# Merged diagonal tiles, a feed-forward in two token groups, and more residual slots in an eight-core transformer kernel

### Which function is being tuned?

```python
# per core: x [2048, 1024]
# layer 0, attention: 16 heads of 64, 4 key heads, each head split in two halves of 32, causal
s1, s2 = (q1 @ k1.T) * 32**-0.5, (q2 @ k2.T) * 32**-0.5      # q, k after rotary embedding
y = (softmax(causal(s1)) - sigmoid(lam) * softmax(causal(s2))) @ v
x = x + (y / rms(y) * w) @ Wout.T
# layer 0, feed-forward in blockwise FP4 (blocks of 16: max, scale, round to a grid of 8 values)
n = layernorm(x)
h = silu(Q(n) @ Q(w_gate).T) * (Q(n) @ Q(w_up).T)            # 1024 -> 2816
x = x + Q(h) @ Q(w_down).T                                  # 2816 -> 1024
# layer 1: a linear attention (theta, phi, g), then two blocks of local attention and a gated
# feed-forward with gelu; the change does not touch them
```

### What does the change do?

It does five things. Attention: the diagonal tiles 3 and 1 of a unit are put in one step of full width, and tile 2 of two neighbouring heads in another, at the end of the unit; the steps fall from 640 to 544 with the same number of elements. Quantizer: the maximum of the next quantum is taken ahead of the rounding of the last, ScalarE's square is cut in halves, and the pace reaches 160 parts by the end of attention (156 before). Output projection: eight slots for x instead of four, two of them loaded during attention. Feed-forward: two groups of 1024 tokens, 12 weight loads instead of 24, four pairs of banks instead of two, and the down products in one block behind each group. The last layer norms follow the new order.

```diff
@@ -394,21 +401,24 @@
 def dve_q(k, q, m):
     n, part = m // 4, m % 4
     if part == 0 and n < NQ:
-        dve_qa(k, q, n)
-    elif part == 1 and n < NQ:
+        dve_qmax(k, q, n)
+    elif part == 1 and n:
+        dve_qt(k, q, n - 1)
+    elif part == 2 and n < NQ:
+        dve_qscale(k, q, n)
         dve_qy(k, q, n)
-    elif part == 2 and n:
-        dve_qt(k, q, n - 1)
     elif part == 3 and n:
         dve_qq(k, q, n - 1)
 
 
-def act_qs(k, q, n):
-    W = q_width(k, n)
-    k.se.wait_ge(q.y, n + 1)
-    if n >= 3:
-        k.se.wait_ge(q.tr[n % 3], 32 * (n // 3))
-    k.se.activation(k.QS2[:, n % 3, 0:W], k.QLD[:, n % 3, 0:W], AF.Square).then_inc(q.sq, 1)
+def act_qs(k, q, m):
+    n, half = m // 2, q_width(k, m // 2) // 2
+    cols = slice(half * (m % 2), half * (m % 2) + half)
+    if m % 2 == 0:
+        k.se.wait_ge(q.y, n + 1)
+        if n >= 3:
+            k.se.wait_ge(q.tr[n % 3], 32 * (n // 3))
+    k.se.activation(k.QS2[:, n % 3, cols], k.QLD[:, n % 3, cols], AF.Square).then_inc(q.sq, 1)
...
-def order0(c):
-    full, diag = list(range(4 * c)), [4 * c + 3, 4 * c + 2, 4 * c + 1, 4 * c]
-    if c == 0:
-        return diag[::-1]
-    out = []
-    for n, kt in enumerate(diag):
-        out += full[c * n:c * n + c] + [kt]
-    return out
+Step = namedtuple("Step", "c h n kind kt")
+
+
+def unit0(c, h):
+    kinds = [("full", kt) for kt in range(4 * c)] + [("d0", 4 * c), ("d31", 4 * c + 3)]
+    return kinds + [("d2", 4 * c + 2)] if h % 2 == 0 else kinds
 
 
 def steps0():
-    out = []
-    for c in range(4):
-        for h in range(16):
-            for n, kt in enumerate(order0(c)):
-                out.append((c, h, n, kt, max(0, 128 * (kt - 4 * c))))
-    return out
+    return [Step(c, h, n, kind, kt) for c in range(4) for h in range(16) for n, (kind, kt) in enumerate(unit0(c, h))]
+
+
+UNIT_END = tuple(accumulate(len(unit0(c, h)) for c in range(4) for h in range(16)))
...
+def blocks0(st):
+    c, h, kt = st.c, st.h, st.kt
+    if st.kind == "d31":
+        return [(h, kt, 0, 3)] + [(h, kt - 2, b, b) for b in range(1, 4)]
+    if st.kind == "d2":
+        return [(h, kt, 0, 2), (h, kt, 1, 3), (h + 1, kt, 2, 2), (h + 1, kt, 3, 3)]
+    return [(h, kt, b, b) for b in range(4)]
...
-        e.activation(k.U0[:, i % 4, :, off:512], k.psA[:, b:b + 2, off:512], AF.Exp).then_inc(s.ex, 1)
-        if k.qs < NQ and pace(max(i - 4, 0)) >= 4 * k.qs + 3:
+        e.activation(k.U0[:, i % 4, :, :], k.psA[:, b:b + 2, :], AF.Exp).then_inc(s.ex, 1)
+        if k.qs < 2 * NQ and pace(max(i - 4, 0)) >= 4 * (k.qs // 2) + 3:
...
-QPACE = ((0, 0), (64, 3), (192, 28), (384, 78), (640, 156))
+NS0 = UNIT_END[-1]
+QPACE = ((0, 0), (40, 3), (144, 30), (312, 86), (NS0, 160))
...
+def xwo(k, j):
+    s = j % 8
+    if s < 2:
+        return k.QPF[:, 4 * s:4 * s + 4, 512:768]
+    if s < 6:
+        return k.XWO[:, s - 2, :].rearrange("p (a b) -> p a b", a=4)
+    return k.QPF[:, 4 * s - 24:4 * s - 20, 768:1024]
+
+
+def sp_wo_load(k, j):
+    if j == 0:
+        k.sy.wait_ge(k.s_att.ms, 12)
+    elif j == 2:
+        k.sy.wait_ge(k.s_att.sc, len(steps0()))
+    elif j == 6:
+        k.sy.wait_ge(k.s_att.ms, 16)
+    elif j >= 8:
+        k.sy.wait_ge(k.st[j // 2 % 4], 32)
+    k.sy.dma_start(out=xwo(k, j), in_=k.xr[:, j, :].rearrange("p (a b) -> p a b", a=4)).then_inc(k.ld4[j // 2 % 4], 16)
...
+def gu_pair(k, n):
+    return (k.psB if n % 4 < 2 else k.psA)[:, 2 * (n % 2):2 * (n % 2) + 2, :]
+
+
+def ffn_group(g):
+    return g // 12, g % 12 // 2, g % 2
...
     for g in range(24):
-        if g < 22:
+        if g % 2 and g < 21:
             g_.wait_ge(s.gu, 4 * g + 4)
-            pool_ffn_load(k, s, g + 2)
-        W = 4 * OCS[g % 6]
+            pool_ffn_load(k, s, g // 2 + 2)
...
+def pe_ffn_down(k, s, jg):
+    t = k.te
+    t.wait_ge(s.wd, 16 * 6)
+    t.wait_ge(s.tr[0], TR0 + 16 * (6 * jg + 5))
+    t.wait_ge(s.h, 48 * jg + 46)
+    for d in range(4):
+        pe_down(k, s, jg, d, 0, 20)
+    t.wait_ge(s.tr[0], TR0 + 16 * (6 * jg + 6))
+    for d in range(4):
+        pe_down(k, s, jg, d, 20, 22).then_inc(s.dm, 1)
+    t.wait_ge(s.h, 48 * jg + 48)
+    for d in range(4, 16):
+        if d == 8:
+            t.wait_ge(s.tr[1], TR0 + 16 * (6 * jg + 6))
+        if d >= 8:
+            t.wait_ge(s.dn, 16 * jg + d - 3)
+        pe_down(k, s, jg, d, 0, 22).then_inc(s.dm, 1)
...
-        t.wait_ge(s.w[g % 2], 32 * (g // 2 + 1))
+        jg, oc, half = ffn_group(g)
+        w, b = OCS[oc], g // 2 % 2
+        if half == 0:
+            t.wait_ge(s.w[b], 32 * (g // 4 + 1))
+        if g == 12:
+            pe_ffn_down(k, s, 0)
         for j4 in range(4):
-            n, i, tok = 4 * g + j4, 4 * oc + j4, slice(512 * jg + 128 * j4, 512 * jg + 128 * j4 + 128)
-            if n >= 2:
-                t.wait_ge(s.h, n - 1)
-            if n < 2:
-                t.wait_ge(k.s_wo.add, 15 + n)
+            n, a = 4 * g + j4, 1024 * jg + 512 * half + 128 * j4
+            gate, up = gu_pair(k, n)[:, 0, 0:w], gu_pair(k, n)[:, 1, 0:w]
+            if n == 0:
+                t.wait_ge(k.s_att.oe, 64)
+            elif n == 2:
+                t.wait_ge(k.s_wo.add, 16)
+            elif n == 48:
+                t.wait_ge(s.dn, 4)
+            elif n == 50:
+                t.wait_ge(s.dn, 16)
+            if n >= 4:
+                t.wait_ge(s.h, n - 3)
...
-            if jg and i in DOWN:
-                d = 8 * (jg - 1) + DOWN.index(i)
-                if i == DOWN[0]:
-                    t.wait_ge(s.wd, 16 * 6)
-                    t.wait_ge(s.tr[0], TR0 + 16 * 3 * jg)
-                    t.wait_ge(s.tr[1], TR0 + 16 * 3 * jg)
-                if d >= 4:
-                    t.wait_ge(s.dn, d - 3)
-                pe_down(k, s, d, k.psB[:, d % 4, :], 0, 22).then_inc(s.dm, 1)
-    t.wait_ge(s.tr[0], TR0 + 16 * 12)
-    t.wait_ge(s.tr[1], TR0 + 16 * 11)
-    for u in range(8):
-        if u < 4:
-            t.wait_ge(s.dn, 24 + u - 3)
-        elif u == 4:
-            t.wait_ge(s.h, 96)
-        pe_down(k, s, 24 + u, (k.psB if u < 4 else k.psA)[:, u % 4, :], 0, 20)
-    t.wait_ge(s.tr[1], TR0 + 16 * 12)
-    for u in range(8):
-        pe_down(k, s, 24 + u, (k.psB if u < 4 else k.psA)[:, u % 4, :], 20, 22).then_inc(s.dm, 1)
+    pe_ffn_down(k, s, 1)
...
+def dve_ffn_x1(k, s, jg):
+    for part in range(4):
+        dve_ffn_q(k, s, 12 * jg + 11, part)
+    for d in range(16 * jg, 16 * jg + 8):
+        dve_down_add(k, s, d)
```

More of the change, by code:

```diff
@@ L353, in dve_qa, with dve_qscale @@
     dve_block_max(k, t, d)
+def dve_qscale(k, q, n):
+    v = k.ve
+    j, W = k.qt[n][0], q_width(k, n)
+    t, r = k.QTS[:, n % 3, 0:W // 16], k.QR[:, n % 2, 0:W // 16]
     v.drain()
@@ L448, in sp_q @@
         sp_qload(k, q, n)
-    for n in range(quants(640)):
+    for n in range(quants(NS0)):
         for c in range(1, 4):
@@ L452, in sp_q @@
                 sp_y0(k, s, c - 1)
+                if c == 3:
+                    sp_wo_load(k, 0)
+                    sp_wo_load(k, 1)
         sp_qload(k, q, n + 3)
@@ L705, in pe_s0 @@
-    mm.then_inc(s.sc, 1)
+        bank, r = k.psA[:, 2 * (i % 2) + j, :], slice(64 * j, 64 * j + 64)
+        keys = k.KP[r, h // 4, 128 * kt:128 * kt + 128]
+        if st.kind == "d31":
+            t.matmul(bank[:, 0:128], keys, k.QP[r, h, q + 384:q + 512], start=True, stop=False, tile_position=(64 * j, 0))
+        elif st.kind == "d2":
+            mm = t.matmul(bank.rearrange("p (a b) -> p a b", a=2), keys, k.QP[r, h:h + 2, q + 256:q + 512],
+                          start=True, stop=False, tile_position=(64 * j, 0))
+        else:
+            mm = t.matmul(bank, keys, k.QP[r, h, q:q + 512], start=True, stop=st.kind == "full",
+                          tile_position=(64 * j, 0))
@@ new lines, in pe_s0 @@
+    if st.kind == "d31":
+        for j in range(2):
+            t.matmul(k.psA[:, 2 * (i % 2) + j, 128:512], k.KP[64 * j:64 * j + 64, h // 4, 128 * kt - 256:128 * kt - 128],
+                     k.QP[64 * j:64 * j + 64, h, q + 128:q + 512], start=False, stop=False, tile_position=(64 * j, 0))
+    if st.kind != "full":
+        two = k.NEGM.unsqueeze(1).broadcast_to((128, 2, 128))
+        for j in range(2):
+            bank = k.psA[:, 2 * (i % 2) + j, :]
+            if st.kind == "d0":
+                mm = t.matmul(bank[:, 0:128], k.idb[:], k.NEGM, start=False, stop=True)
+            elif st.kind == "d31":
+                mm = t.matmul(bank[:, 0:256].rearrange("p (a b) -> p a b", a=2), k.idb[:], two, start=False, stop=True)
+            else:
+                mm = t.matmul(bank.rearrange("p (a b) -> p a b", a=2)[:, :, 0:128], k.idb[:], two, start=False, stop=True)
@@ L713, in pe_pv0 @@
-    if n == 0 and m >= 2:
+    if st.n == 0 and h % 2 == 0 and m >= 2:
         t.wait_ge(s.oe, m - 1)
+    if st.kind == "d2" and m >= 1:
+        t.wait_ge(s.oe, m)
     for j in range(2):
-        for b in range(off // 128, 4):
```

(138 more changed lines are left out.)

61 lines of the change are left out of this document (29 added, 32 removed).

### What does the profiler show before the change?

The page is one execution under the profiler, slowest core; times in us unless marked ns, Lnnn a source line. Parts: engine busy times, 40 slices in busy tenths (PEclk is TensorE's granted clock), DMA queues, the critical chain, the costliest instruction groups (busy, mean ns, idle before and its releaser), DMA issues.

```text
span 3088.0 us, 47446 instructions; the slowest of 8 cores (3071.4 to 3088.0 us)
## 1 busy us (share of the span) xinstructions
PE 2647.2 (86%) x17140; PEld 1314.5 (43%) x17320; DVE 1649.0 (53%) x1934; ACT 1444.0 (47%) x1876; POOL 366.6 (12%) x258
## 2 busy tenths in 40 slices
PE   3987778777766789989899886999999886999998
PEld 2444444444432344444444442444444452444444
DVE  7856998898973666766446443221214635221223
ACT  5778899999940222221247855110105875110110
POOL 0000223223231221212100000000000000000000
PEclk9977887877888899999999898999999998999999
DMA  7320437656669666675653003422443012430434
GB/s 188 62 75 24 95 94 157 147 138 150 163 191 249 162 169 144 150 177 101 145 84 57 13 18 62 75 45 35 75 79 56 8 22 41 77 64 14 76 92 157
DMA packets 328497, 303.33 MB, mean 98 GB/s; under 512 B 261968, under 2 KB 270416, under 8 KB 323152
## 3 DMA queue, kind: packets, MB, share of 16 engines
q1 hardware_dynamic: 289952, 180.74, 24.6%
q0 software_dynamic: 38320, 119.55, 19.1%
HBM read 275.46 MB, written 42.47 MB: 103 GB/s over the span
## 4 chain that ended last, share of the span: by engine, by line
PE 63%; ACT 15%; issue 6%; DMA 5%; DVE 5%; DVEq 2%; SPq 1%; POOL 1%; ACTq 1%; POOLq 0%
PE psA L1735 19%; PE psB L1756 10%; ACT ARENA L757 7%; PE psA L700 5%; PE psB L1054 4%; PE psA L1498 3%; DMA ARENA<-wquT_s 3%; PE psB L717 3%; PE psA L1072 3%; ACT ARENA L1649 3%; PE psA L1075 3%; PE psA L1702 2%; PE psA L1511 2%; PE psA L569 2%; PE psA L704 1%
## 5 line engine op out<-in xcount | busy, mean ns | idle before, releaser
L1735 PE MATMUL psA<-QBUF,ARENA 128*128 128x512 bf16 x2696 | 597.1, 381 | 23.5 <-DVE ARENA L1884 20.3
L757 ACT ACTIVATE ARENA<-psA 128x1024 bf16<-128x1024 f32 (+3 forms) x640 | 542.3, 897 | 73.9 <-PE psA L704 34.4
L1735 PEld LDWEIGHTS psA<-QBUF,ARENA 128*128 128x128 bf16 x2752 | 270.1, 98 | 350.6 <-issue 30.4
L700 PE MATMUL psA<-ARENA 64*128 64x512 bf16 (+3 forms) x1280 | 275.6, 421 | 158.5 <-ACT ARENA L757 144.9
L1828 ACT ACTIVATE ARENA<-psA,B1GC 128x512 bf16<-128x512 f32 x168 | 115.2, 687 | 612.0 <-PE psA L1735 612.0
L1884 DVE SCALAR_TENSOR_TENSOR ARENA<-psA,B1AC,ARENA 128x512 bf16<-128x512 f32 (+1 forms) x176 | 131.9, 750 | 476.9 <-ACT ARENA L1828 468.2
L1756 PE MATMUL psB<-ARENA 128*128 128x512 bf16 x1382 | 305.0, 379 | 1.4
L717 PE MATMUL psB<-ARENA 128*128 128x65 bf16 x4352 | 286.1, 213 | 1.2 <-ACT ARENA L757 0.6
L717 PEld LDWEIGHTS psB<-ARENA 128*128 128x128 bf16 x4352 | 218.0, 110 | 115.5 <-issue 115.5
L1072 PE MATMUL psA<-ARENA 128*128 128x512 bf16 (+1 forms) x750 | 178.6, 381 | 69.6 <-DMA ARENA<-wquT_s 55.7
L418 POOL TENSOR_TENSOR ARENA<-ARENA,QBUF 128x2048 bf16<-128x2048 bf16 (+1 forms) x42 | 151.4, 3606 | 626.7 <-DVE ARENA L391 626.7
(11 more groups left out here) (288 smaller groups left out, 3617.2 us busy)
## 6 DMA issues: line engine op xcount, KB each, us to landing
ARENA<-w POOLq DMA_DIRECT2D x84, 512.0 KB, 5.1
ARENA<-wqgT_s POOLq DMA_DIRECT2D x20, 1024.0 KB, 5.9
ARENA<-wquT_s POOLq DMA_DIRECT2D x20, 1024.0 KB, 10.2
ARENA<-x_in SPq DMA_DIRECT2D x32, 512.0 KB, 7.8
x_s<-ARENA SPq DMA_DIRECT2D x32, 512.0 KB, 5.6
ARENA<-x_s SPq DMA_DIRECT2D x32, 512.0 KB, 4.6
QBUF<-wg SPq DMA_DIRECT2D x22, 512.0 KB, 4.6
QBUF<-wu SPq DMA_DIRECT2D x22, 512.0 KB, 4.1
```

What stands on the lines that cost most here:

```text
L700: mm = t.matmul(k.psA[:, 2 * (i % 2) + j, off:512], k.KP[64 * j:64 * j + 64, h // 4, 128 * kt:128 * kt + 128], k.QP[64 * j:64 * j + 64, h, ...
L757: e.activation(k.U0[:, i % 4, :, off:512], k.psA[:, b:b + 2, off:512], AF.Exp).then_inc(s.ex, 1)
L1735: mm = t.matmul(k.psA[:, 2 * (st % 2) + ag, :], k.W1S[:, n % 4, ag, ic, :], k.XH[:, ic, c:c + 512], start=(ic == 0), stop=(ic == 7))
```

### What were the times without the change?

| what | value |
|---|---|
| time, median of 3 | 3089.96 us (3086.97 to 3179.67) |
| profiled execution: time / span of the slowest core | 3089.6 / 3088.0 us |
| granted TensorE clock, mean of the core shown | 0.920 of full |
| TensorE / VectorE / ScalarE / GpSimd busy | 2647.2 / 1649.0 / 1444.0 / 366.6 us |
| L1072 (gate product) idle before, of that for the weight load | 69.6 us, 55.7 us |
| one run of 22 chained matmuls of the down product (L1054) in the chain that ended last | 4.75 us |
| same chain: spans of waits on the load of x in the output projection (DMA ARENA<-x_in) | 6.82, 11.09, 6.38, 5.58, 6.22 us |
| VectorE in the feed-forward: product with up (L1222) / each of four quantizer passes over 128x2048 (L313, L1170, L1173, L1176) | 0.63 / 2.3 us |

### What did the forecast say?

Attention was taken as bound by ScalarE, the projection by loads of x, the feed-forward by weight waits, then VectorE. 13 + 27 + 50 - 10 - 10 + 8 = 78 us off 3090 gave 3012, predicted as 3010 us (2970 to 3052).

### Faster or slower?

The edit saved 1.7% of the run time.

The changed kernel takes 3036.74 us (median; 3089.4 us for the kernel before). The ratio is 0.9828, with a 95% interval of 0.9804 to 0.9852: it is 53 us, or 1.7%, faster. The forecast was 3010 us, 79 us faster.

The account below looks back on a forecast made before the run.

Parts of the forecast that it names:

- Waits for weights: Feed-forward: with half the loads, TensorE's 55.7 us of waits for weights go except at the start, 50 us gained.
- The pace of VectorE in the feed-forward: Feed-forward gate and up products: turn VectorE-bound near 14.7 us a group of 512, 10 us lost.
- The down block's stalls behind the reload of x: Feed-forward: the down block waits for the reload of x behind the layer norm, about 5 us twice.
- the last adds: End of the feed-forward: the spread of the last adds ahead of layer 1 returns some 8 us.
- Attention: Attention stage: 96 fewer exponential steps save 18 us, halved squares give back 7.5 us; 13 us gained.
- the idle time of ScalarE: Attention: ScalarE's 34.5 us idle before the exponentials should shrink a little, VectorE soon becoming the limit.
- Output projection: Output projection, bound by loads of x: slots filled ahead take most of TensorE's wait away, 27 us gained.

### Why the prediction kept its range and missed in its terms

The kernel became 53 us faster, 3036.7 us; 3010 us (2970 to 3052) had been forecast. The likeliest outcome named, over 2% faster at a chance of 0.73, did not come: 1.7% lies within 2%, which had 0.25. By the medians of eight cores, the feed-forward gained 23.9 us, the output projection 17.0 us and attention 12.0 us. **The main cause, behind the largest gain of a stage, is that the feed-forward loads its gate and up weights 12 times instead of 24.** With 24 loads put into the changed kernel, and nothing else altered, the time went to 1.0020 of the kernel before (3096 us), and TensorE waited 98.0 us for weights where it had waited 2.8 us. That 59 us is the price of 24 loads in the new arrangement; it is not what the rebuilt stage brought over the old one, since the new arrangement costs something itself. With the whole old feed-forward put back the kernel was 21 us slower. The merged diagonals weigh as much: without the merge it was 25 us slower, and the intervals do not part these two. With four slots for x it was 15 us slower, and with the quantizer's old order and whole squares 12 us faster by its median. Together (21 + 25 + 15 - 12) that is 49 of the 53 us.

- **Waits for weights: right.** The forecast took 50 of 55.7 us away; 52.9 us went. Over all eight cores they were 42.9 to 55.7 us before and 2.3 to 10.4 us after.
- **The pace of VectorE in the feed-forward: this step failed.** It was said that gate and up products turn VectorE-bound at about 14.7 us a group of 512 tokens, 10 us lost. The engine was right and the size was not. The period is 15.55 us: 1.56 us of waiting for the square on ScalarE, as allowed for, and 0.79 us for the first silu of the next group, which had been left out; short gaps make the rest. TensorE's waits for the product with up rose from 9.3 us to 47.4 us, so 38 of the 53 us that the weights gave came back as a new wait. With the square moved under three products of VectorE the period was 14.38 us and the kernel 15 us faster, 10.1 us of it in this stage (12.5 us by the medians). One more wait sits at the end of each half, where VectorE still has a wide group to quantize while TensorE's own group is half as wide (6.1 us of waiting ahead of the first down block, part of the 47.4 us).
- **The rest of the feed-forward.** The down block's stalls behind the reload of x were put at 5 us twice; VectorE does wait 24.2 us for that reload, in two pieces, but TensorE only 3.7 us, since it has four banks to fill meanwhile. For the last adds 8 us had been counted as a gain, and a wait of 7.2 us ahead of the last down products is indeed gone. The stage gained 31.0 us on the slowest cores and 23.9 us by the medians, where 38 had been forecast.
- **Attention: right by errors that cancel.** The forecast was 18 us for 96 fewer exponentials, less 7.5 us for halved squares, 13 us with some idle time: measured 13.8 us on the slowest cores, 12.0 us by the medians. But undoing the merge alone made attention 28.3 us longer by the medians, and putting back the quantizer's old order and its whole squares made it 11.3 us shorter. The step that failed is the idle time of ScalarE. It was read as 34.5 us from rows that begin at 350 us, while attention begins at 191 us; over all of attention ScalarE stood still 73.9 us ahead of the exponentials. That fell to 36.2 us, 14.9 us of the fall in the first query chunk (24.4 to 9.5). Most of it came back elsewhere: ahead of the squares ScalarE stood still 1.1 us before and 34.1 us after, so that the two together fell only from 75.0 to 70.3 us. With the old order and whole squares put back, the idle time ahead of the squares was 12.1 us. By the medians the merge brings 28.3 us and order and halves cost 11.3 us, which would make 17.0 us where 12.0 came. The missing 5 us may be the one quantum more that is quantized within attention now; that was not run by itself.
- **Output projection: right mechanism, wrong size.** Twenty-seven us were forecast, 16.0 us came (17.0 by the medians). The forecast was larger than the wait that it was to shorten: TensorE waited 25.5 us for the adds before and 13.7 us after. With eight slots VectorE still waits 29.5 us for x (37.0 us before), since the DMA engines are then full: their share is 1.00 from 867 to 939 us. It was 0.91 already from 881 to 969 us before, and the rate is the same, 259 and 260 GB/s. Worked out from these rates, the stage moves about 18.7 MB where it moved 22.8 MB. So more slots did not make the transfers faster; two of the loads were merely started earlier.
- **Behind the change** nothing was forecast and nothing moved: 1534.6 us before and 1534.4 us after by the medians.

Whether four pairs of banks earn anything over two was not run by itself. The kernel with the old feed-forward and the one with 24 loads together say that, apart from the halved loads, the new arrangement costs: with 24 loads each, it takes 613.7 us against 578.3 us for the interleaved one (medians 611.9 and 569.5).

VectorE's wait for GpSimd in the quantizer was for the most part not taken away by the new order but moved: the small scaling behind the maximum fell from 1367 to 370 ns on average and the first rounding rose from 2284 to 2970 ns, so 0.3 us a quantum was saved and 0.7 us only changed its place. The Trainium skill says in "SBUF — State Buffer", section "Who interferes with whom", that an instruction of VectorE with two inputs in SBUF contends with one of GpSimd that reads SBUF, that the one that starts later blocks fully, and that a reduction never does. This trace agrees: GpSimd's product ended at 845.14 us, the reduction that ran beside it kept its 1.75 us, and the rounding that began under it took 4.38 us instead of 2.29. Whether another instruction of VectorE in that place would gain anything was not run.

### What carries over to other kernels?

Where a shared operand is loaded once per group, count what doubling the tokens per load takes off the waits, above all where the queue that issues the load stands behind other work, and then look for the engine that sets the pace next: here it took back 38 of 53 us. Before calling a stage bound by an engine with 80% of busy time, walk one period of it and add every hop to another engine and back. Let the rows that a forecast rests on cover the whole stage. A term that comes out right in total can still be two wrong ones: undo the parts one at a time, and compare all cores and not only the slowest.

### What did the runs show of the hardware beyond that?

In the first query chunk TensorE was counted busy 36.67 of 40 us at a granted clock of 0.59 before, and 31.94 of 40 us at 1.00 after, with near idleness from 181 to 191 us ahead of both (1.04 and 1.11 of 10 us busy). So the stretch with the higher busy share had the lower clock. These are the slowest cores: over all eight, the clock from 201 to 241 us was 0.59 to 0.82 before and 0.96 to 1.00 after. The small tiles alone do not settle it. With the merge undone in the changed kernel, the same instructions ran at 1.00 on four cores, at 0.89 on one and at 0.71 on three. The chunk ended at 251.4 to 253.0 us on the four cores and at 260.2 to 260.5 us on the three; in the changed kernel it ended at 243.1 to 246.3 us. What decides between the two levels on a core is not shown by these runs.
